# Eight-core graph network kernel, layer 3: four GpSimd tiles split into a Relu part and a product with the edges on PE

## The chip, the cores and the metric

One Trainium2 chip, eight NeuronCores. Each core computes one element of the batch of eight with the same program; nothing is exchanged between cores. The metric is the device time in microseconds of the slowest core. A core has PE (TensorE, matmuls into PSUM), DVE (VectorE), ACT (ScalarE) and POOL (GpSimd), each with its own instruction stream, ordered only by semaphores.

## What is computed

Four graph layers on x[8, 1024, 128] with one shared 0/1 adjacency; each is `x = x + layer(relu(layernorm(x)))`. The change is in the last one, attention with eight heads of 16 columns:

```python
x_proj = jnp.einsum('bnd,hdf->bhnf', x, W)
e_src = jnp.einsum('bhnf,hf->bhn', x_proj, a_src)
e_dst = jnp.einsum('bhnf,hf->bhn', x_proj, a_dst)
e = leaky_relu(e_src[..., :, None] + e_dst[..., None, :], 0.2)
e = e + (softplus(beta_tilde) * jnp.log(prior + EPS))[:, None, :, :]
e = jnp.where(adj[None, None, :, :] > 0, e, neg_inf)
attn = softmax(e, axis=-1)
h = jnp.einsum('bhij,bhjf->bhif', attn, x_proj)
out = h.transpose(0, 2, 1, 3).reshape(B, N, D) @ W_out.T
```

The kernel never forms e. Up to factors that cancel in the softmax, the exponential of leaky_relu(s_i + d_j) is `d * max(r_i, c_j)`, with r from the row's source term, c and d from the neighbour's. So an unnormalised weight is `max(r, c) * edge`, where `edge` is the masked and powered prior, and d is put into the values v3 ahead of time.

## The kernel before

Each core holds N = 1024 nodes as T = 8 blocks of 128 partitions. Layer 3 runs in two groups of four heads (g = 0, 1); a group goes through the eight neighbour blocks c. One such step is a *chunk* n = 8g + c (CHUNKS3 = 16), and a chunk has four *tiles* (n, k), k the head within its group, each 128 neighbours by 1024 rows: 64 tiles in all.

A tile needs the factor r of its head, spread over 128 partitions. PE spreads it by a matmul of 32 rows with the identity (`row_factors`, L929) into PSUM: `slot[0..2]` for k = 0, 1, 2 and the accumulator `acc` for k = 3, each followed by `r3_psum`. The order of heads is FACTORS_SPREAD = (2, 3, 0, 1, 7, 4, 5, 6).

- VectorE makes a tile in one instruction straight from PSUM (L1756): `(slot[k] max c) * edge`, into a ring of 12 buffers, in a hand-written VECTOR_ORDER: (0,2), (1,2), (0,0), (0,1), (1,0), (1,1), (2,0), and so on. From its 13th tile on it waits (`pv3_done`) until PE has summed the chunk whose tile lay in that buffer.
- [...] ScalarE therefore copies the factors of heads 3, 7, 2 and 6 to SBUF (`keep_factors`, L1210; `fac3_ready`), and makes `relu(r - c) + c` of a tile in two instructions (L1226 Relu with bias -c, then, behind a semaphore, L1227 Identity with bias c); GpSimd multiplies by the edges (L537), into a ring of 8. GpSimd has tile k = 3 of every chunk, and k = 2 too in the chunks named by SHARED: 16 + 4 = 20 tiles. VectorE has 44.

PE (from L948 on) runs the chunks in order. At the start of a group it opens the accumulator with a product of one row (`sv3` with `empty_row`, L968), for which the factor in `acc` (group 0) or the sums of the group before (group 1) must have been copied out. Then, for each chunk, once all its tiles are there, it does for both halves of 512 rows the four heads' matmuls (L975): `v3[:, c, 4g + h, :]` (32 columns) times the tile, each head into its own 32 partitions of `acc`. Three chunks before the end of group 0 (n = 5) it first spreads heads 4, 5 and 6 as VectorE frees each slot. After chunk 7 ScalarE copies the sums (`tA`, L1237), in its order behind the tiles of chunk 9. At n = 13 PE transposes group 0's sums.

The parts that the change touches: SHARED and the lists made from it, the loop over chunks in `layer3` of the tensor block, and ScalarE's loop over GpSimd's tiles.

Of the kernel before, what the change touches and what calls it, by code (L numbers as in the profile page):

```python
# [11 lines left out]
ACT = mybir.ActivationFunctionType  # L12
# [10 lines left out]
P = 128  # L23
B, N, D = 8, 1024, 128
T = N // P
HALF = 512
# [3 lines left out]
SLOT3 = 32  # L30
# [31 lines left out]

CHUNKS3 = H3 * T // 4
REFILL = 3
SHARED = (3, 5, 9, 12)
G0_DONE = 13
FACTORS_SPREAD = (2, 3, 0, 1, 7, 4, 5, 6)
ROW_TILE = 32
FACTORS_KEPT = (3, 7, 2, 6)
# [18 lines left out]
def tiles_until(order, n):  # L88

    return 1 + max(at for at, (m, _) in enumerate(order) if m <= n)  # L90
# [50 lines left out]
    "r3_psum fac3_ready v3_ready "  # L141


    "p3_ready t3_ready p3_pool pv3_done o3_ready on3_psum on3_read cn3_ready cT3_psum cT3_ready o3_psum x_done")


class Links:
# [26 lines left out]
def build(nc, a, out):  # L174
    with ExitStack() as ctx:
        def sb(name, shape, dt=F32):
            return ctx.enter_context(nc.sbuf_tensor(name, shape, dt))
# [6 lines left out]
        edge = sb("edge", [P, T, N])  # L184
# [40 lines left out]
        cn3 = hn[:]  # L225
        v3 = sb("v3", [P, T, H3, SLOT3])

        bnst = sb("bnst", [P, T, 6])
        mv = sb("mv", [P, T, 2])
        rstd, minus_half = (sb(n, [P, T]) for n in ("rstd", "minus_half"))  # L230
# [113 lines left out]
        def tile3(n, k):  # L344

            if k in by_gpsimd(n):
                return pool_ring3[POOL_ORDER.index((n, k)) % len(pool_ring3)]
            return ring3[VECTOR_ORDER.index((n, k)) % len(ring3)]


        sums3 = acc[:].rearrange("p i c -> p (i c)")
# [189 lines left out]
        def _(pe):  # L541
            mm = nc.tensor.matmul
# [330 lines left out]
            def layer3():  # L873
# [75 lines left out]
                for n in range(CHUNKS3):  # L949
                    g, c = n // T, n % T  # L950
                    if n == T - REFILL:

                        for k in range(3):
                            pe.wait_ge(S["p3_ready"], VECTOR_ORDER.index((T - 1, k)) + 1)
                            row_factors((4 + k,), slots[k:k + 1])
                    if n == G0_DONE:

                        pe.wait_ge(S["o3_ready"], 1)
                        pe.wait_ge(S["p3_ready"], VECTOR_ORDER.index((CHUNKS3 - 1, 0)) + 1)
                        transpose_blocks(sums3_nat[0], tA).then_inc(S["on3_psum"], 1)  # L960
                    if c == 0:

                        if g == 0:
                            pe.wait_ge(S["fac3_ready"], 2)
                        else:
                            pe.wait_ge(S["o3_ready"], 1)
                        for i in range(NH):
                            mm(sums3[:, i * HALF:(i + 1) * HALF], sv3[0:1, g * P:(g + 1) * P],  # L968
                               empty_row[:, i * HALF:(i + 1) * HALF], start=True, stop=False)

                    pe.wait_ge(S["p3_ready"], tiles_until(VECTOR_ORDER, n))
                    pe.wait_ge(S["p3_pool"], tiles_until(POOL_ORDER, n))
                    for i in range(NH):
                        for h in range(4):
                            last = mm(sums3[32 * h:32 * h + 32, i * HALF:(i + 1) * HALF], v3[:, c, 4 * g + h, :],  # L975
                                      tile3(n, h)[:, i * HALF:(i + 1) * HALF],
                                      start=False, stop=(c == T - 1))
                        if n == CHUNKS3 - 1 and i == 0:
                            last.then_inc(S["pv3_done"], 1)
                    last.then_inc(S["pv3_done"], 1)  # L980
# [24 lines left out]
        def _(act):  # L1005
# [183 lines left out]
            def layer3():  # L1189
# [18 lines left out]
                def keep_factors(h, src):  # L1208
                    act.wait_ge(S["r3_psum"], FACTORS_SPREAD.index(h) + 1)
                    go(fac3[h], src, ACT.Copy).then_inc(S["fac3_ready"], 1)  # L1210

                accs = acc[:].rearrange("p i c -> p (i c)")
                act.wait_ge(S["nc3_ready"], 1)
                keep_factors(3, accs)
                for n in range(CHUNKS3):
                    g, c = n // T, n % T
                    for k in by_gpsimd(n):
                        h = 4 * g + k
                        before = POOL_ORDER.index((n, k)) - len(pool_ring3)

                        if before >= 0:
                            act.wait_ge(S["pv3_done"], POOL_ORDER[before][0] + 1)

                        act.wait_ge(S["fac3_ready"], FACTORS_KEPT.index(h) + 1)
                        tile = tile3(n, k)
                        link(go(tile, fac3[h], ACT.Relu, bias=nc3[:, c, h:h + 1]))  # L1226
                        go(tile, tile, ACT.Identity, bias=c3[:, c, h:h + 1]).then_inc(S["t3_ready"], 1)  # L1227

                    if n == 1:
                        keep_factors(7, accs)  # L1230
                        act.wait_ge(S["p3_ready"], VECTOR_ORDER.index((1, 2)) + 1)
                        keep_factors(2, slot[2])
                    if n == T:
                        keep_factors(6, slot[2])
                    if n == T + 1:
                        act.wait_ge(S["pv3_done"], T)
                        go(tA[:], sums3, ACT.Copy).then_inc(S["o3_ready"], 1)  # L1237
# [590 lines left out]
```

## Time and profile before

| | |
|---|---|
| time, median of 3 runs | 287.47 us (287.3 to 287.52) |
| the profiled execution's own time | 288.15 us |
| its span, on the slowest core (core 5) | 286.3 us |
| spans of all cores | 282.5 to 286.3 us |
| layer 3's tiles on the slowest core | 220.0 to 275.8 us |

All rows below are of core 5, with times from its first instruction. L numbers are lines of the kernel before. A timeline row gives start, duration and, for merged instructions, their number; what stands in brackets is how long the engine was idle before, and what it waited for. PE is the matmul itself; DVE, ACT, POOL as above. [...]

### The profile page before, as it was taken

What the parts mean: (1) busy time and instruction counts of PE and PEld (TensorE: products, weight loads), DVE (VectorE), ACT (ScalarE), POOL (GpSimd) and SP (SyncE); (2) the same over time, 40 slices, a digit from 0 to 9 for tenths busy, and PEclk for the clock granted to TensorE, in tenths of its full rate; (3) what the DMA queues carried; (4) which work ended last, traced back from release to release, by engine and by line L of the source; (5) the groups of instructions that cost most, each with busy time, mean ns of one, the idle gap of its engine ahead of it and who ended that gap; (6) DMA issues with size and microseconds to landing.
All of it is one profiled execution on the core that took longest, in us unless ns stands there. A gap on an engine that the chain in (4) does not pass through costs nothing.

```text
span 286.3 us, 5289 instructions; the slowest of 8 cores (282.5 to 286.3 us)
## 1 busy us (share of the span) xinstructions
PE 253.0 (88%) x2011; PEld 136.7 (48%) x2011; DVE 237.5 (83%) x437; ACT 206.8 (72%) x294; POOL 186.1 (65%) x138
## 2 busy tenths in 40 slices
PE   3979889999997989879999999999997398789885
PEld 3542222223224678846767777777764122122224
DVE  3475989888998798687997999999858999999953
ACT  1354847887776798955899899887644999789921
POOL 7127175797746610139999999999620689977950
PEclk9997979999999999999999999999999669697999
DMA  4999000000000020002440000000000000000001
GB/s 120 209 326 322 25 0 2 1 0 2 0 3 1 0 76 0 2 0 78 143 149 1 2 2 2 0 2 2 3 1 0 0 2 0 0 2 0 0 2 73
DMA packets 3912, 11.15 MB, mean 39 GB/s; under 512 B 688, under 2 KB 944, under 8 KB 3888
## 3 DMA queue, kind: packets, MB, share of 16 engines
q1 hardware_dynamic: 3600, 10.16, 11.5%
q10 hardware_dynamic: 288, 0.66, 1.1%
q8 instruction: 16, 0.26, 0.4%
q14 instruction: 8, 0.07, 0.1%
HBM read 10.29 MB, written 0.52 MB: 38 GB/s over the span
## 4 chain that ended last, share of the span: by engine, by line
PE 46%; DVE 11%; ACT 6%; issue 2%; POOL 0%; DVEq 0%; ACTq 0%; POOLq 0%
PE psum L551 11%; PE acc L975 8%; PE acc L824 6%; PE psum L802 6%; DVE ring L1756 3%; PE psum L787 3%; PE acc L968 2%; DVE tiles L1756 1%; ACT edge L1104 1%; ACT edge L1098 1%; PE psum L929 1%; PE acc L847 1%; DVE ring L1605 1%; DVE hT L1756 1%; ACT tiles L1226 1%
## 5 line engine op out<-in xcount | busy, mean ns | idle before, releaser
L537 POOL TENSOR_TENSOR tiles<-tiles,edge 128x1024 f32<-128x1024 f32 x20 | 46.9, 2379 | 16.9 <-ACT tiles L1227 16.9
L1068 ACT ACTIVATE ring<-psum 128x1024 f32<-128x1024 f32 x32 | 31.1, 1021 | 18.6 <-PE psum L668 18.6
L1605 DVE CUSTOM_DVE_ANT_0 ring<-psum,maskB 128x1024 f32<-128x1024 f32 x32 | 39.0, 1217 | 0.0
L1153 ACT ACTIVATE ring<-ring,small 128x1024 f32<-128x1024 f32 x32 | 36.6, 1145 | 0.2 <-DVE small L1605 0.2
L478 POOL TENSOR_TENSOR xs<-xs,tC 128x512 f32<-128x512 f32 x13 | 20.8, 1599 | 22.4 <-DVE tC L1412 22.4
L975 PE MATMUL acc<-tiles,v 128*32 128x512 f32 x128 | 33.5, 671 | 1.2 <-POOL tiles L537 1.2
L551 PE MATMUL psum<-ident,ring 128*128 128x128 f32 x256 | 33.6, 274 | 0.0
L551 PEld LDWEIGHTS psum<-ident,ring 128*128 128x128 f32 x256 | 29.4, 140 | 5.5 <-issue 1.9
L1756 DVE SCALAR_TENSOR_TENSOR ring<-psum,vn,edge 128x1024 f32<-128x1024 f32 x24 | 29.1, 1278 | 1.6 <-issue 0.6
L498 POOL TENSOR_SCALAR maskB<-v 128x1024 bf16<-128x1024 int32 x8 | 28.9, 3637 | 2.0 <-DVE hn L1310 1.2
L1402 DVE TENSOR_SCALAR ring<-ring 128x1024 f32<-128x1024 f32 x26 | 21.8, 844 | 7.2 <-ACT ring L1068 6.8
L975 PE MATMUL acc<-ring,v 128*32 128x512 f32 x96 | 26.6, 712 | 1.1 <-DVE hT L1756 1.1
L1227 ACT ACTIVATE tiles<-tiles,vn 128x1024 f32<-128x1024 f32 x20 | 23.0, 1149 | 0.7
L409 POOL TENSOR_SCALAR rstd<-mv 128x4 f32<-128x4 f32 (+3 forms) x12 | 2.8, 234 | 31.5 <-DVE mv L1296 24.2
L802 PE MATMUL psum<-stacks 128*128 128x512 f32 x64 | 23.0, 441 | 0.1
L456 POOL TENSOR_SCALAR pair<-maskB 128x512 f32<-128x512 bf16 x6 | 15.0, 2496 | 12.0 <-DVE maskB L1330 11.9
L684 PE MATMUL acc<-ring,ones 128*32 128x512 f32 x128 | 17.9, 633 | 5.1 <-DVE ring L1399 3.1
L824 PE MATMUL acc<-pair,vn 128*32 128x128 f32 x128 | 19.8, 278 | 0.0
L660 PE MATMUL psum<-kq 32*128 32x512 f32 x128 | 19.2, 671 | 0.0
L684 PE MATMUL acc<-ring,vn 128*32 128x512 f32 x128 | 18.0, 637 | 1.1 <-DVE tC L1412 1.1
L1226 ACT ACTIVATE tiles<-pair,vn 128x1024 f32<-128x1024 f32 x16 | 18.2, 1138 | 0.0
L512 POOL TENSOR_TENSOR edge<-edge,mask 128x1024 f32<-128x1024 f32 x8 | 17.0, 2143 | 0.0
(289 smaller groups left out, 676.8 us busy)
## 6 DMA issues: line engine op xcount, KB each, us to landing
edge<-in_adjT SPq DMA_DIRECT2D x8, 512.0 KB, 13.5
v<-in_adj SPq DMA_DIRECT2D x8, 512.0 KB, 3.3
rows<-in_rows ACTq DMA_DIRECT2D x1, 640.0 KB, 9.5
xin<-in_x SPq DMA_DIRECT2D x2, 256.0 KB, 3.4
out<-xs SPq DMA_DIRECT2D x2, 256.0 KB, 2.1
wT<-in_matrices SPq DMA_DIRECT2D x1, 320.0 KB, 15.1
wT<-in_matrices SPq DMA_DIRECT2D x1, 256.0 KB, 5.5
w<-in_L_gnn_W SPq DMA_DIRECT2D x2, 64.0 KB, 14.6
```

The costliest lines, as they stand in the source:

```text
L498: pool.tensor_scalar(maskB[:, c, :], adj_stage[:, c % 2, :].bitcast(I32), 0.0, -BIG, ALU.is_equal, ALU.mult).then_inc(S["maskN_ready"], 1)
L537: pool.tensor_tensor(tile, tile, edge[:, n % T, :], ALU.mult).then_inc(S["p3_pool"], 1)
L551: last = nc.tensor.transpose(dst[:, t * P:(t + 1) * P], src[:, t * P:(t + 1) * P], ident[:])
L684: last = mm(acc[h * DH0:(h + 1) * DH0, k, :], lhs, ring[:, (2 * m + h // 2) % RING, (h % 2) * HALF:(h % 2 + 1) * HALF], start=True, stop=True)
L802: last = mm(slot[1 - w % 2][:, cs], qs[:, h, blk * P:(blk + 1) * P], ks[:, h, cs], start=True, stop=True)
L824: last = mm(ctx2_at(blk)[h * DH0:(h + 1) * DH0], vn[:, c * P + h * DH0:c * P + (h + 1) * DH0], pT[(H0 * blk + h) % PT_RING][:, c * P:(c + ...
L975: last = mm(sums3[32 * h:32 * h + 32, i * HALF:(i + 1) * HALF], v3[:, c, 4 * g + h, :], tile3(n, h)[:, i * HALF:(i + 1) * HALF], start=Fal ...
L1068: go(ring[:, u % RING, :], slot[slot0(u)], ACT.Exp, scale=SCALE).then_inc(S["e0_done"], 1)
L1153: go(ring[:, w % RING, :], ring[:, w % RING, :], ACT.Exp, scale=-1.0, bias=nm2[:, w:w + 1], accum_out=z2[:, w:w + 1]).then_inc(S["p2_ready ...
L1227: go(tile, tile, ACT.Identity, bias=c3[:, c, h:h + 1]).then_inc(S["t3_ready"], 1)
L1605: v.tensor_tensor_reduce(out=ring[:, w % RING, :], in0=slot[1 - w % 2], in1=maskB[:, w // H0, :], scale=-SCALE, scalar=-FLOOR, op0=ALU.add ...
L1756: v.scalar_tensor_tensor(out=tile3(n, k), in0=slot[k], scalar=c3[:, c, h:h + 1], in1=edge[:, c, :], op0=ALU.max, op1=ALU.mult).then_inc(S[ ...
```

## The change

Two tiles of GpSimd in each group (SPLIT3: (0,3), (1,3), (8,3), (9,3)) are made without the Identity: since `(relu(r - c) + c) * edge` is `relu(r - c) * edge + c * edge`, GpSimd multiplies only the Relu by the edges, and PE adds `(c v3) x edge` to the same sums. ScalarE makes `v3c` = c * v3 (128x32) for it. For the first tile the Relu reads the factor in `acc` itself, and the copy of that factor (`keep_factors(3, ...)`) comes behind it. SHARED gets a fifth chunk and other ones, so that GpSimd makes 21 tiles and VectorE 43; both orders follow from it.

```diff
-SHARED = (3, 5, 9, 12)
+SHARED = (3, 5, 9, 11, 13)
+SPLIT3 = ((0, 3), (1, 3), (8, 3), (9, 3))
...
+        v3_scaled = sb("v3_scaled", [P, len(SPLIT3), SLOT3])
...
+        def v3c(n, k):
+
+            return v3_scaled[:, SPLIT3.index((n, k)), :]
...
                     pe.wait_ge(S["p3_pool"], tiles_until(POOL_ORDER, n))
+                    split = [k for k in range(4) if (n, k) in SPLIT3]
+                    for k in split:
+                        pe.wait_ge(S["v3c_ready"], SPLIT3.index((n, k)) + 1)
                     for i in range(NH):
+                        for k in split:
+                            mm(sums3[32 * k:32 * k + 32, i * HALF:(i + 1) * HALF], v3c(n, k),
+                               edge[:, c, i * HALF:(i + 1) * HALF], start=False, stop=False)
                         for h in range(4):
...
                 act.wait_ge(S["nc3_ready"], 1)
-                keep_factors(3, accs)
                 for n in range(CHUNKS3):
...
-                        act.wait_ge(S["fac3_ready"], FACTORS_KEPT.index(h) + 1)
+                        if n == 0:
+                            act.wait_ge(S["r3_psum"], FACTORS_SPREAD.index(h) + 1)
+                        else:
+                            act.wait_ge(S["fac3_ready"], FACTORS_KEPT.index(h) + 1)
                         tile = tile3(n, k)
-                        link(go(tile, fac3[h], ACT.Relu, bias=nc3[:, c, h:h + 1]))
-                        go(tile, tile, ACT.Identity, bias=c3[:, c, h:h + 1]).then_inc(S["t3_ready"], 1)
+                        factor = accs if n == 0 else fac3[h]
+                        if (n, k) in SPLIT3:
+
+                            go(tile, factor, ACT.Relu, bias=nc3[:, c, h:h + 1]).then_inc(S["t3_ready"], 1)
+                            if n == 0:
+                                keep_factors(3, accs)
+                                act.wait_ge(S["v3_ready"], 1)
+                            go(v3c(n, k), v3[:, c, h, :], ACT.Copy,
+                               scale=c3[:, c, h:h + 1]).then_inc(S["v3c_ready"], 1)
+                        else:
+                            link(go(tile, factor, ACT.Relu, bias=nc3[:, c, h:h + 1]))
+                            go(tile, tile, ACT.Identity, bias=c3[:, c, h:h + 1]).then_inc(S["t3_ready"], 1)
```

## Rows read from the trace of the kernel before

**Rows 1.** The page, first part: busy us (share of the span) and instructions of each engine.
```profile
PE 253.0 (88%) x2011; PEld 136.7 (48%) x2011; DVE 237.5 (83%) x437; ACT 206.8 (72%) x294; POOL 186.1 (65%) x138
```

**Rows 2.** The chain that ended last, in order of time: start us, us, what.
```profile
220.09 1.03 ACT pair L1210
...
264.84 7.24 DVE ring L1756 x6
```

**Rows 3.** Timeline of PE: factors, one-row product, first and last passes of sums.
```profile
221.17 1.13 PE L929 MATMUL acc<-tB,ident 32*128 32x512 f32 x4 [0.36 <-ACT pair L1210]
226.66 3.77 PE L968 MATMUL acc<-maskB,vn 1*128 1x512 f32 x4 [4.37 <-ACT pair L1210]
230.37 1.08 PE L975 MATMUL acc<-ring,v 128*32 128x512 f32 x3
...
231.22 1.07 PE L975 MATMUL acc<-ring,v 128*32 128x512 f32 x3
...
235.08 0.60 PE L975 MATMUL acc<-ring,v 128*32 128x512 f32 x3
...
235.50 0.60 PE L975 MATMUL acc<-ring,v 128*32 128x512 f32 x3
...
242.35 1.13 PE L929 MATMUL psum<-tB,ident 32*128 32x512 f32 x4 [1.03 <-DVE ring L1756]
...
259.01 1.07 PE L975 MATMUL acc<-tiles,v 128*32 128x512 f32 x2
...
277.65 0.60 PE L975 MATMUL acc<-ring,v 128*32 128x512 f32 x2
```

**Rows 4.** Timeline of VectorE: the values, waits between tiles, the last tile.
```profile
218.40 1.22 DVE L1729 TENSOR_TENSOR v<-psum,vn 128x1024 f32<-128x1024 f32 x1
...
236.24 6.05 DVE L1756 SCALAR_TENSOR_TENSOR ring<-psum,vn,edge 128x1024 f32<-128x1024 f32 x5 [0.61 <-issue]
...
262.44 2.48 DVE L1756 SCALAR_TENSOR_TENSOR tiles<-psum,vn,edge 128x1024 f32<-128x1024 f32 x2 [0.43 <-PE acc L975]
...
274.48 1.28 DVE L1756 SCALAR_TENSOR_TENSOR tC<-psum,vn,edge 128x1024 f32<-128x1024 f32 x1
```

**Rows 5.** Timeline of GpSimd in layer 3: three of the four runs of products.
```profile
223.62 4.68 POOL L537 TENSOR_TENSOR tiles<-tiles,edge 128x1024 f32<-128x1024 f32 x2 [11.83 <-ACT tiles L1227]
229.82 21.07 POOL L537 TENSOR_TENSOR tiles<-tiles,edge 128x1024 f32<-128x1024 f32 x9 [1.52 <-ACT tiles L1227]
...
259.13 16.47 POOL L537 TENSOR_TENSOR tiles<-tiles,edge 128x1024 f32<-128x1024 f32 x7 [1.64 <-ACT tiles L1227]
```

**Rows 6.** Timeline of ScalarE: copy of head 7's factor, copy of group 0's sums.
```profile
225.61 1.00 ACT L1210 ACTIVATE pair<-acc 128x1024 f32<-128x1024 f32 x1
...
255.82 1.02 ACT L1237 ACTIVATE tA<-acc 128x1024 f32<-128x1024 f32 x1 [0.90 <-PE acc L975]
```

**Rows 7.** Windows: stretch, its us, busy us by engine (PE first), PEclk, DMA, GB/s.
```profile
224.40:226.60 2.20, 0.00 (x0) 0.00 (x0) 2.20 (x3) 2.17 (x4) 2.20 (x2) 0.50 0.00 0
226.70:230.30 3.60, 3.60 (x4) 1.12 (x4) 3.60 (x4) 3.57 (x4) 2.08 (x2) 0.50 0.00 0
230.40:234.60 4.20, 4.20 (x21) 0.96 (x24) 4.20 (x5) 4.13 (x5) 4.20 (x3) 0.50 0.01 4
...
244.90:249.10 4.20, 3.79 (x8) 0.73 (x8) 4.20 (x4) 2.60 (x3) 4.20 (x3) 0.50 0.00 0
249.10:251.70 2.60, 2.60 (x17) 0.61 (x19) 2.60 (x3) 2.34 (x3) 1.79 (x1) 0.50 0.00 0
...
255.80:258.50 2.70, 1.61 (x4) 0.66 (x4) 2.70 (x4) 2.65 (x3) 1.70 (x1) 1.00 0.00 0
...
259.00:261.90 2.90, 2.90 (x17) 0.79 (x20) 2.90 (x3) 2.87 (x4) 2.76 (x2) 0.50 0.00 0
```

**Rows 8.** Groups by line, ScalarE: small copies with and without a pointer operand.
```profile
L1124 ACT ACTIVATE pair<-psum,small 128x128 f32<-128x128 f32 x8 | 2.3, 381 | 0.0
...
L1206 ACT ACTIVATE vn<-vn 128x64 f32<-128x64 f32 x1 | 0.2, 240 | 0.0
```

More of the change, by code:

```diff
@@ L141 @@
     "r3_psum fac3_ready v3_ready "
-    "p3_ready t3_ready p3_pool pv3_done o3_ready on3_psum on3_read cn3_ready cT3_psum cT3_ready o3_psum x_done")
+    "p3_ready v3c_ready t3_ready p3_pool pv3_done o3_ready on3_psum on3_read cn3_ready cT3_psum cT3_ready o3_psum x_done")
 class Links:
```

## The prediction

> **What bounds the kernel now.** I read the page first: the span is 286.3 us and the busiest engine, PE, has 88% of it, so no engine is the bound throughout [rows 1]. The change touches only layer 3, from 220 us on, so next comes the chain of waits there, which runs through ScalarE, PE and VectorE in turn [rows 2]; the timelines of the engines show where each takes over. ScalarE makes its first two GpSimd tiles before it copies head 7's factor out of the accumulator, so PE idles 4.37 us until its one-row product at 226.66 [rows 3]. VectorE is nearly full: six tiles take 7.24 us and one 1.28, so the pitch is (7.24 - 1.28) / 5 = 1.19 us, 44 times, with waits of 0.61 us before 236.24 and 0.43 before 262.44 [rows 2, 4]. GpSimd makes 20 tiles at 2.35 us (16.47 / 7); its last run starts at 259.13, after ScalarE's copy of the first group's sums at 255.82, and ends at 275.60 [rows 5, 6]. VectorE's last tile ends at 275.76 [rows 4]. Both ends are level: the end hangs on two engines at once, and the tail behind them (last sums, transposes, output) is one that the change leaves alone.
>
> The span is 286.3 us, the profiled execution 288.15, the median of the three runs 287.47, so I take 0.7 us off what the profile's own clock gives.
>
> **PE's price, which decides most.** A sum of a chunk is eight matmuls (two halves, four heads), each recorded as two passes. Four heads lie on four different column tiles of the array and start together: one pass of all four takes 0.85 us at the lower clock (230.37 to 231.22) and 0.43 at the upper one (235.08 to 235.50) [rows 3]. So a chunk is 4 passes, 3.41 us or 1.71 us. The added matmul `v3c x edge` writes the column tile of head 3, which is also the one head 3's own matmul needs; it can start with heads 0 to 2, but head 3 then follows behind it. A split chunk is therefore 8 passes, and four chunks grow by 4 passes each: 1.71 us or 3.41 us. The least it could cost is nothing (third rival), the most the lower clock's price; I take the clock as it falls in these stretches.
>
> It falls badly. The granted clock was 0.50 from 224.4 until 234.6, again from 244.9 to 251.7, and from 259.0 to 261.9: the first matmuls of both groups, those that double, begin at 1.2 GHz [rows 7]. Before it rose, PE had done sums for 4.2, 2.6 and 2.9 us [rows 7].
>
> **The change part by part, first group.** ScalarE reads head 3's factor from PSUM (220.09; its copy took 1.03, and I take 1.05), then copies it (1.02), makes `v3c` (its nearest rows are 0.38 for 128 columns with a pointer and 0.24 for 64 without; I take 0.3), the Relu of (1,3) and again 0.3 [rows 2, 8]. In the kernel before, the copy at 220.09 (1.03) and four steps filled the time to 225.61, so a step is (225.61 - 221.12) / 4 = 1.12 us [rows 2, 6]; two of them, the Identities, are gone. GpSimd gets its first tile at 221.2 instead of 223.62 [rows 5]. Its third tile, behind ScalarE's copies of heads 7 and 2, comes 1.8 us earlier too (228.0, not 229.82); neither gains anything by itself, as it must wait again at the group's end for the copy of the sums [rows 5, 6]. Head 7's copy comes at 223.8 (220.09 + 1.05 + 1.03 + 0.3 + 1.12 + 0.3) instead of 225.61, 1.8 us earlier. It must still wait for PE's products of head 7, which now wait for the later first copy: 222.2 plus 1.13 is 223.3, in time [rows 3]. The two new waits cost nothing: ScalarE's for `v3` was met at 219.62 [rows 4], and PE's for `v3c` is over before the GpSimd tile that it also needs, which takes 2.35 us from the same Relu. No DMA and no queue is moved.
>
> PE's one-row product L968 thus starts at 224.85, still after the clock has fallen, and ends 3.77 us later at 228.6. Chunk 0 takes 8 passes; with the clock rising after 3.4 us (the rows say 2.6 to 4.2) that is 4 low and 4 high ones, to 233.7. Chunk 1 is 8 high ones, to 237.1 (236.7 to 237.6). In the kernel before chunk 1's sums were through at 235.50 + 0.43 = 235.93 [rows 3]. VectorE's 14th tile reuses the buffer of tile (1,2) and waits for just that: it starts at 237.4 rather than 236.24, **1.2 us later** [rows 4]. PE's 1.03 us of slack before its next factors (242.35) covers chunks 2 to 4 [rows 3]. VectorE's order up to tile (7,2) is unchanged, so that 1.2 us passes through heads 4 to 6's factors and chunks 5 to 7 to ScalarE's copy of the sums: 257.0 rather than 255.82 [rows 6].
>
> **Second group, VectorE's way.** Chunk 8 starts at 260.2 (259.01 and 1.2) [rows 3]. With 2.9 us at the lower clock as before, 3.5 passes, and 4.5 more at 0.43 they end at 265.1; VectorE, which waited for chunk 8 until 262.44, now waits until 265.2, 2.8 us behind [rows 4, 7]. It has two tiles (2.4 us) before it needs chunk 9, which is 8 high passes and ends at 268.5: another 1.0 us. One tile fewer is made there, 1.19 us. Sum: 2.8 + 1.0 - 1.2 = 2.6 us later for the last chunks.
>
> **Second group, GpSimd's way.** The chunks that give a second tile to GpSimd go from (3, 5, 9, 12) to (3, 5, 9, 11, 13), so behind ScalarE's copy of the sums GpSimd has eight tiles and not seven. The first can't start before that copy: 260.3 + 8 x 2.35 = 279.1, against 275.60 [rows 5]. Chunk 15 follows with 4 passes, 280.8, where the last passes before ended at 278.1 (277.65 and 0.43) [rows 3]. That is 2.7 us later. Both ways agree at 2.7 us, so the saved VectorE tile is worth nothing: GpSimd would be late by the 2.35 us alone. ScalarE's savings at (8,3) and (9,3) (0.8 us each) fall before its wait for the copy, where it idles 0.90 us already [rows 6].
>
> 288.15 + 2.7 - 0.7 = **290.2 us**. The bounds are 1.5 us (another core's clock rises sooner) and 4 us (it rises later in either group): 288.9 to 291.5.
>
> **Rivals.** *The clock stays low through the split chunks.* For it: a busy PE is not enough. It was busy for 3.6 us with one-row products (226.7 to 230.3) and 3.79 of 4.2 us with 32-row products (244.9 to 249.1) and the clock stayed at 0.50; it even fell at 258.5 with PE occupied by one-row products. It rose only behind sums with all four column tiles at work [rows 7]. A split chunk has head 3's column tile alone at work in half of its passes. Against it: it uses all 128 rows throughout, and five matmuls where there were four; no row shows such a mix. Price: chunks 0 and 1 take 16 x 0.853 = 13.65 us from 228.6, to 242.3, 6.3 us late; group 1 starts 6 us late and its first two chunks take 13.65 us instead of 4.9, some 8.7 more, less the tile. That is 11 to 14 us: about 300 (298 to 302).
>
> *The clock stays high, and the kernel is faster.* PE's gap before L968 shrinks from 4.37 us to 1.5. If that keeps 2.4 GHz, L968 ends at 226.6, chunks 0 and 1 at 233.4, VectorE's wait of 0.6 us goes, and if the later fall goes too, factors and chunks 5 to 7 end 2.9 us earlier. Then GpSimd ends at 259.13 - 2.9 + 18.8 = 275.0, and the end comes 1.3 us earlier: 286.2. It decides at the granted clock of 224 to 231. The trace speaks against it: the fall came at 224.4, before L968 would start even now, and behind nothing but 1.13 us of 32-row products since 221.17, which stay as they are [rows 3, 7]. [...]
>
> *The added matmuls cost nothing*, as if they ran beside the others: then GpSimd's eighth tile alone counts, 2.35 us less VectorE's and PE's gains of some 1.2, 288.6. Against it, no row has two matmuls on one column tile at once.
>
> **Chances.** Forecast 0.45, clock low throughout 0.35, matmuls free 0.07, clock high 0.08, and 0.05 for no change (gain and loss of 1.3 us cancelling). About 0.2% (0.6 us) is what a measurement here can tell. Slower 0.87, same 0.05, faster 0.08. The range reaches from the lower bound of the third rival to the upper one of the first: 288.4 to 302. The forecast's own is 288.9 to 291.5.
>
> **What would show it.** The sums' matmuls of chunks 0, 1, 8 and 9 spaced over 8 passes; VectorE's wait at 236 grown to some 1.8 us and a new one near 266; GpSimd's last run of eight tiles ending near 279; the granted clock rising near 232. If it rises only beyond 240, the first rival holds; if it is 1.00 at 226, the second. If GpSimd's last run has eight tiles and yet ends before 276, my account of its start is wrong.

## The result and the profile after

The changed kernel is slower: 291.84 us is the median of four runs (290.6 to 293.9), against 287.5 (four runs, 287.3 to 290.4) for the kernel before, measured beside it. The ratio is 1.0149, with a 95% interval of 1.011 to 1.0188. All ratios here leave out the executions in which the cores of one die ran at a lower clock, or that were over 1.5% longer than the fastest of their kernel; the trace of row_filled, an experiment below, is of one of the latter kind. The profiled execution took 290.6 us, its longest span is 288.4 us (core 3), and the kernel before had 288.15 and 286.3 (core 5).

Two kernels are compared most sharply inside layer 3, because the cores enter it at different times (VectorE's first tile starts at 216.5 to 220.0 us on the eight cores before). So I take VectorE's first tile as zero. First that row of the kernel before, and then VectorE's timeline after; in brackets stands the idle time before the row and what ended it.

```profile
220.04 7.24 DVE L1756 SCALAR_TENSOR_TENSOR ring<-psum,vn,edge 128x1024 f32<-128x1024 f32 x6 [0.43 <-PE acc L929]
```

```profile
219.72 7.24 DVE L1780 SCALAR_TENSOR_TENSOR ring<-psum,vn,edge 128x1024 f32<-128x1024 f32 x6 [0.43 <-PE acc L935]
...
236.63 6.05 DVE L1780 SCALAR_TENSOR_TENSOR ring<-psum,vn,edge 128x1024 f32<-128x1024 f32 x5 [1.33 <-issue]
...
264.46 2.48 DVE L1780 SCALAR_TENSOR_TENSOR tiles<-psum,vn,edge 128x1024 f32<-128x1024 f32 x2 [2.10 <-PE acc L987]
...
267.89 6.05 DVE L1780 SCALAR_TENSOR_TENSOR ring<-psum,vn,edge 128x1024 f32<-128x1024 f32 x5 [0.96 <-PE acc L987]
...
276.57 1.28 DVE L1780 SCALAR_TENSOR_TENSOR hT<-psum,vn,edge 128x1024 f32<-128x1024 f32 x1
280.97 0.26 DVE L1761 RECIPROCAL vn<-psum 128x16 f32<-128x16 f32 x1 [3.13 <-PE psum L557]
```

The delay is in three waits, less one tile that VectorE no longer makes. The 14th tile waits 1.33 us where it waited 0.61, the tile that needs chunk 8 summed waits 2.10 us where it waited 0.43, and the wait of 0.96 us for chunk 9 is new [rows 4]. From the first tile to the end of the last it is 277.85 - 219.72 = 58.13 us, against 55.72 before (275.76 - 220.04): 2.41 us more. To the last instruction of the core it is 66.21 and 63.80, again 2.41.

GpSimd after, and ScalarE's copy of the sums:

```profile
221.03 4.68 POOL L543 TENSOR_TENSOR tiles<-tiles,edge 128x1024 f32<-128x1024 f32 x2 [9.57 <-ACT tiles L1243]
227.39 21.03 POOL L543 TENSOR_TENSOR tiles<-tiles,edge 128x1024 f32<-128x1024 f32 x9 [1.68 <-ACT tiles L1251]
253.17 4.73 POOL L543 TENSOR_TENSOR tiles<-tiles,edge 128x1024 f32<-128x1024 f32 x2 [4.76 <-ACT tiles L1251]
259.49 18.77 POOL L543 TENSOR_TENSOR tiles<-tiles,edge 128x1024 f32<-128x1024 f32 x8 [1.59 <-ACT tiles L1251]
```

```profile
219.77 1.12 ACT L1243 ACTIVATE tiles<-acc,vn 128x1024 f32<-128x1024 f32 x1 [1.35 <-PE acc L935]
220.79 1.02 ACT L1222 ACTIVATE pair<-acc 128x1024 f32<-128x1024 f32 x1
221.69 0.32 ACT L1247 ACTIVATE v_scaled<-v,vn 128x32 f32<-128x32 f32 x1
...
223.16 1.02 ACT L1222 ACTIVATE pair<-acc 128x1024 f32<-128x1024 f32 x1
...
256.17 1.03 ACT L1261 ACTIVATE tA<-acc 128x1024 f32<-128x1024 f32 x1 [1.82 <-PE acc L987]
```

GpSimd gets its first tile 2.3 us sooner, counted from the zero (1.31 us behind it, 3.58 before), and spends the gain in a wait of 4.76 us ahead of 253.17, where it waited 1.88 before. The last run has eight tiles and ends at 278.26, 58.54 us from the zero against 55.56 [rows 5]. The copy of the sums starts at 36.45 us instead of 35.78 [rows 6].

PE's timeline after, in which L984 is the added matmul and L987 the four heads':

```profile
221.86 1.13 PE L935 MATMUL acc<-tB,ident 32*128 32x512 f32 x4 [1.37 <-ACT pair L1222]
224.23 3.34 PE L974 MATMUL acc<-maskB,vn 1*128 1x512 f32 x4 [1.25 <-ACT pair L1222]
227.50 1.06 PE L984 MATMUL acc<-edge,v_scaled 128*32 128x512 f32 x1
227.51 1.07 PE L987 MATMUL acc<-ring,v 128*32 128x512 f32 x3
...
229.21 1.06 PE L987 MATMUL acc<-tiles,v 128*32 128x512 f32 x1
229.22 1.08 PE L987 MATMUL acc<-ring,v 128*32 128x512 f32 x3
...
230.92 1.33 PE L984 MATMUL acc<-edge,v_scaled 128*32 128x512 f32 x2
232.09 0.59 PE L987 MATMUL acc<-tiles,v 128*32 128x512 f32 x1
232.09 0.63 PE L987 MATMUL acc<-ring,v 128*32 128x512 f32 x3
...
232.95 1.02 PE L984 MATMUL acc<-edge,v_scaled 128*32 128x512 f32 x2
...
259.41 1.06 PE L984 MATMUL acc<-edge,v_scaled 128*32 128x512 f32 x1
```

A column tile is here the 32 columns of PE at work (the second number of 128*32) that write one head's 32 partitions of `acc`. In the kernel before, head 3's passes have rows of their own, and the other three heads' are in [rows 3]:

```profile
230.39 1.06 PE L975 MATMUL acc<-tiles,v 128*32 128x512 f32 x1
231.24 1.06 PE L975 MATMUL acc<-tiles,v 128*32 128x512 f32 x1
...
234.66 0.59 PE L975 MATMUL acc<-tiles,v 128*32 128x512 f32 x1
235.09 0.59 PE L975 MATMUL acc<-tiles,v 128*32 128x512 f32 x1
```

So the four heads start within 0.02 us of each other (230.37 and 230.39), and the next four passes come 0.85 us later at a granted clock of 0.50 and 0.43 us later at 1.00. L975 has 256 records (128 from `tiles`, 96 from `ring`, 32 from `hT` and `tC`) for the 128 matmuls of 16 chunks, two of each.

In the changed kernel the added matmul starts with heads 0 to 2 (227.50 and 227.51), and on head 3's column tile the order is: added matmul from 227.50, head 3's own from 229.21, the second half's added matmul from 230.92, its own from 232.09, and the next chunk at 232.95. That is eight passes in 5.45 us, where a chunk had four. The windows of the same stretches (us, then busy us by engine, PE first, then PEclk) show where the clock was:

```profile
224.40:227.50 3.10, 3.10 (x4) 0.79 (x4) 3.10 (x4) 3.07 (x4) 1.42 (x2) 0.55 0.00 0
227.50:231.50 4.00, 4.00 (x18) 0.93 (x18) 4.00 (x4) 3.94 (x4) 4.00 (x2) 0.50 0.02 4
231.50:235.00 3.50, 3.50 (x24) 1.01 (x26) 3.50 (x4) 3.47 (x4) 3.50 (x3) 1.00 0.00 0
...
259.50:262.00 2.50, 2.50 (x16) 0.51 (x17) 2.50 (x3) 2.47 (x3) 2.50 (x2) 0.50 0.00 0
262.00:265.00 3.00, 3.00 (x20) 0.85 (x13) 0.90 (x2) 2.94 (x4) 3.00 (x2) 0.96 0.00 0
```

The granted clock was 0.50 when the split chunks began and rose to 1.00 while they ran, in both groups. (The traces give it as this share alone; 1.2 and 2.4 GHz are the prediction's names for 0.50 and 1.00.) In the first group it rose 11.8 us behind VectorE's first tile, where it had been 14.6 (234.64 - 220.04) [rows 7]. The cores are not alike in this: on six of the eight it rose at 11.6 to 12.3 us, on cores 1 and 6 at 14.2 and 14.1. There the 14th tile waited longer, as this row of core 1 shows:

```profile
235.54 6.05 DVE L1780 SCALAR_TENSOR_TENSOR ring<-psum,vn,edge 128x1024 f32<-128x1024 f32 x5 [2.14 <-PE acc L987]
```

### The profile page after: what moved, and what is told of

It is laid out like the page before. It is cut to its first block, busy times and chain, and to the rows that moved or that the text cites. A ratio compares the mean times of both kernels' runs of the same rounds, so it can differ in the third digit from the quotient of the medians.

```text
span 288.4 us, 5323 instructions; the slowest of 8 cores (285.2 to 288.4 us)
## 1 busy us (share of the span) xinstructions
PE 257.8 (89%) x2027; PEld 139.3 (48%) x2027; DVE 238.0 (83%) x436; ACT 205.6 (71%) x296; POOL 188.4 (65%) x139
## 4 chain that ended last, share of the span: by engine, by line
PE 62%; DVE 16%; ACT 9%; DMA 6%; issue 4%; POOL 1%; SPq 1%; DVEq 0%; ACTq 0%; POOLq 0%
PE psum L557 10%; PE acc L987 10%; PE acc L830 6%; PE psum L808 6%; PE acc L690 5%; DMA edge<-in_adjT 4%; PE psum L793 3%; PE acc L984 3%; PE psum L666 3%; ACT ring L1080 2%; PE acc L974 2%; DVE ring L1426 2%; PE psum L674 1%; DVE edge L1383 1%; DVE ring L1780 1%
## 5 line engine op out<-in xcount | busy, mean ns | idle before, releaser
L543 POOL TENSOR_TENSOR tiles<-tiles,edge 128x1024 f32<-128x1024 f32 x21 | 49.2, 2386 | 17.6 <-ACT tiles L1243 9.6
L987 PE MATMUL acc<-tiles,v 128*32 128x512 f32 x132 | 34.5, 649 | 0.0
L987 PE MATMUL acc<-ring,v 128*32 128x512 f32 x96 | 26.8, 698 | 0.8 <-DVE ring L1780 0.8
L1426 DVE TENSOR_SCALAR ring<-ring 128x1024 f32<-128x1024 f32 x26 | 23.3, 904 | 4.7 <-ACT ring L1080 4.3
L462 POOL TENSOR_SCALAR pair<-maskB 128x512 f32<-128x512 bf16 x6 | 15.3, 2555 | 11.7 <-DVE maskB L1354 11.6
L690 PE MATMUL acc<-ring,ones 128*32 128x512 f32 x128 | 17.0, 604 | 6.1 <-DVE ring L1423 3.3
L1251 ACT ACTIVATE tiles<-tiles,vn 128x1024 f32<-128x1024 f32 x17 | 19.6, 1152 | 0.6
L666 PE MATMUL psum<-kq 32*128 32x512 f32 x128 | 18.2, 640 | 0.0
L690 PE MATMUL acc<-ring,vn 128*32 128x512 f32 x128 | 16.8, 594 | 1.0 <-DVE tC L1436 1.0
L1780 DVE SCALAR_TENSOR_TENSOR tiles<-psum,vn,edge 128x1024 f32<-128x1024 f32 x12 | 14.6, 1278 | 2.1 <-PE acc L987 2.1
## 6 DMA issues: line engine op xcount, KB each, us to landing
wT<-in_matrices SPq DMA_DIRECT2D x1, 320.0 KB, 14.2
```

Source lines behind the costliest of these rows:

```text
L543: pool.tensor_tensor(tile, tile, edge[:, n % T, :], ALU.mult).then_inc(S["p3_pool"], 1)
L690: last = mm(acc[h * DH0:(h + 1) * DH0, k, :], lhs, ring[:, (2 * m + h // 2) % RING, (h % 2) * HALF:(h % 2 + 1) * HALF], start=True, stop=True)
L1426: v.tensor_scalar(tile, tile, E_LO, E_HI, ALU.max, ALU.min).then_inc(S["p0_ready"], 1)
L1780: v.scalar_tensor_tensor(out=tile3(n, k), in0=slot[k], scalar=c3[:, c, h:h + 1], in1=edge[:, c, :], op0=ALU.max, op1=ALU.mult).then_inc(S[ ...
```

## The experiments

**Theory.** The added matmuls double PE's passes in four chunks, and VectorE waits for these chunks. Beside it GpSimd has an eighth tile behind the copy of the sums. Each of the two is late by itself, so undoing one gives only part of the time back. **Rival A:** only PE's passes cost. **Rival B:** only GpSimd's share costs.

The table has all kernels. The ratio is that of whole times against the kernel before on the same chip (its medians there were 287.5 to 289.7 us, so times of different rows are not compared directly). Diffs are against the changed kernel up to the left-out matmuls, where nothing else is said, and against the kernel before after that. The other four columns are means over the eight cores of one profiled execution, in us from VectorE's first tile of layer 3: when the copy of the first group's sums starts, when VectorE's and GpSimd's last tiles end, and when the core's last instruction ends.

| kernel | ratio, 95% interval | copy | VectorE | GpSimd | end |
|---|---|---|---|---|---|
| before | 1 | 36.27 | 56.22 | 56.06 | 64.30 |
| after | 1.0149, 1.0110 to 1.0188 | 36.92 | 58.61 | 59.02 | 66.70 |
| share_only | 1.0101, 1.0062 to 1.0141 | 35.97 | 55.63 | 58.07 | 65.72 |
| splits_only | 1.0164, 1.0111 to 1.0216 | 36.63 | 59.92 | 56.37 | 68.00 |
| split_first_group | 1.0035, 0.9999 to 1.0071 | 36.60 | 57.05 | 56.38 | 65.13 |
| split_second_group | 1.0131, 1.0086 to 1.0176 | 35.96 | 58.61 | 55.71 | 66.70 |
| no_added_matmuls | 1.0056, 1.0018 to 1.0093 | 35.63 | 55.31 | 57.74 | 65.39 |
| splits_no_matmuls | 0.9963, 0.9935 to 0.9990 | 35.79 | 55.50 | 55.57 | 63.59 |
| row_moved_before | 1.0036, 1.0005 to 1.0067 | 35.55 | 56.83 | 55.28 | 64.91 |
| row_moved_after | 1.0040, 1.0010 to 1.0070 | 35.36 | 55.52 | 57.44 | 65.10 |
| row_filled | 1.0022, 0.9985 to 1.0060 | 35.78 | 57.03 | 55.50 | 65.12 |
| late_normalise | 1.0015, 0.9984 to 1.0046 | 35.98 | 54.61 | 55.79 | 63.44 |
| row_filled_late | 0.9980, 0.9947 to 1.0013 | 35.55 | 53.59 | 55.30 | 63.88 |
| share_early2 | 0.9908, 0.9871 to 0.9944 | 33.13 | 53.82 | 52.90 | 61.91 |

**The new shares alone**, a diff against the kernel before.

```diff
-SHARED = (3, 5, 9, 12)
+SHARED = (3, 5, 9, 11, 13)
```

> Theory: the change costs time by two ways that are each enough, GpSimd's eighth tile behind ScalarE's copy of the first group's sums, and PE's doubled passes in the second group. This kernel has only the first: chunks (3, 5, 9, 11, 13) give GpSimd a second tile, nothing is split. Its last run grows from seven tiles to eight (some 18.8 us), and the end comes 2.0 to 2.4 us later: 289.5 to 289.9 us. Rival A, only PE's added passes cost: VectorE has one tile fewer to make at the end, and the time stays at 287.5 or goes down to 286.3.

Layer 3 takes 65.72 us, 1.4 more than before, and the ratio lies clear of 1: rival A falls. VectorE's way is open (0.46 us for chunk 8, as before), and at the end it stands still for 5.12 us while GpSimd's eighth tile is made:

```profile
262.41 2.48 DVE L1756 SCALAR_TENSOR_TENSOR tiles<-psum,vn,edge 128x1024 f32<-128x1024 f32 x2 [0.46 <-PE acc L975]
...
280.53 0.26 DVE L1737 RECIPROCAL vn<-psum 128x16 f32<-128x16 f32 x1 [5.12 <-PE psum L551]
```

The delay in layer 3 is 1.4 and not the 2.0 to 2.4 expected. The table says why. The sums' normalisation ended its wait 3.12 us behind VectorE's last tile in the kernel before (59.34, a mean like the others, less 56.22), but only 2.70 us behind GpSimd's here (60.77 - 58.07). GpSimd alone would have ended the kernel before at 56.06 + 2.70 = 58.76, and so had 0.58 us to spare. (60.77 - 59.34 is 1.43, and with the 0.58 it is the 2.01 by which GpSimd's last tile is late.)

**The splits alone**, with the shares of before; then only those of the first group, and only those of the second:

```diff
-SHARED = (3, 5, 9, 11, 13)
+SHARED = (3, 5, 9, 12)
```

> All four splits and the factor read from PSUM, with the old shares (3, 5, 9, 12). Theory: VectorE waits some 2.8 us for chunk 8 and 1.0 for chunk 9 as after the change, and no tile is taken off it, so 3.0 to 3.8 us later: 290.5 to 291.3 us. Rival B, only GpSimd's eighth tile costs and PE's added passes hide beside it: the time goes back to 287.5 to 288.2.

```diff
-SHARED = (3, 5, 9, 11, 13)
-SPLIT3 = ((0, 3), (1, 3), (8, 3), (9, 3))
+SHARED = (3, 5, 9, 12)
+SPLIT3 = ((0, 3), (1, 3))
```

> Only tiles (0,3) and (1,3) are split, old shares. Theory by the prediction's steps: VectorE's 14th tile 0.7 to 1.2 us later, the copy of the sums and chunk 8 as much, and nothing more to catch: 288.2 to 288.7 us; less if VectorE gets part of it back in its 0.43 us wait for chunk 8, so 287.7 at the least. If the low clock of the first group spreads (a rival of the prediction), 290 or more.

```diff
-SHARED = (3, 5, 9, 11, 13)
-SPLIT3 = ((0, 3), (1, 3), (8, 3), (9, 3))
+SHARED = (3, 5, 9, 12)
+SPLIT3 = ((8, 3), (9, 3))
...
                 act.wait_ge(S["nc3_ready"], 1)
+                keep_factors(3, accs)
                 for n in range(CHUNKS3):
...
```

> Only tiles (8,3) and (9,3) are split, old shares, the first group as before the change. Theory: the first group's end doesn't move; chunk 8 takes four more passes with the clock low in part, chunk 9 four more at the upper clock, and VectorE's 0.43 us wait for chunk 8 becomes 1.5 to 2.2 us with a second wait of about 1 us behind it: 2.2 to 2.8 us later, 289.7 to 290.3 us. If rival B holds (PE's passes hidden), 287.5.

In the last kernel ScalarE copies the first factor ahead of the loop again, and all its Relus read the copies.

All four splits cost 3.70 us in layer 3, more than the whole change does (2.40), so rival B falls as well. The first group's cost 0.83 and the second's 2.40; together that is 3.2. VectorE's waits in the kernel with all four splits are those of the change, but on the profiled core with a longer one for chunk 8:

```profile
265.26 2.48 DVE L1780 SCALAR_TENSOR_TENSOR tiles<-psum,vn,edge 128x1024 f32<-128x1024 f32 x2 [3.80 <-PE acc L987]
...
268.69 2.48 DVE L1780 SCALAR_TENSOR_TENSOR ring<-psum,vn,edge 128x1024 f32<-128x1024 f32 x2 [0.96 <-PE acc L987]
```

The remaining 0.5 us comes with the clock. On three of the eight cores (3, 5 and 7) it rose in the second group only 45.4 us behind the first tile, VectorE waited these 3.80 us, and layer 3 took 68.5 to 68.6. On four it rose at 42.7 to 43.1 us, the wait was 2.1, and layer 3 took 67.3 to 67.5. (On core 4 it rose late in the first group, and layer 3 took 68.9.)

GpSimd's last tile ends at 56.37, about where it did. So here PE's passes alone set the end, by way of VectorE. The new shares, put on top, give 1.30 us back (68.00 to 66.70). Between the cores on which the clock rose early in both groups, four here and six in the changed kernel, it is 1.12 (67.35 to 66.23). That is about the one tile, 1.19 us, that VectorE is spared: it counts nearly in full as long as VectorE is the late one.

**The added matmuls left out**, with both kinds of shares:

```diff
-                        for k in split:
-                            mm(sums3[32 * k:32 * k + 32, i * HALF:(i + 1) * HALF], v3c(n, k),
-                               edge[:, c, i * HALF:(i + 1) * HALF], start=False, stop=False)
```

> The changed kernel with the matmuls of v3c and the edges left out; ScalarE's and GpSimd's work stay, so what is missing is c times the edges in the four split tiles. Theory: PE's way of the delay goes, and GpSimd's eighth tile remains, so the end falls where the kernel with the new shares alone had it: 1.4 us later than before in layer 3, 289.0 to 290.5 us, ratio near 1.007. VectorE waits no more near 264 and 268 us. Rival A, PE's passes are the whole cost: 287.5 or less. Rival B, they cost nothing: 291.5.

> The same with the old shares (3, 5, 9, 12), again without the added matmuls. Theory: with neither of the two ways left, layer 3 takes what it took before, 64.3 us on the mean of the cores (62.5 to 64.5), 3.7 us less than with the matmuls: 286.8 to 288.0 us. If ScalarE's new order or the earlier Relu cost something by itself, it is seen here as what is left over before.

This is the plainest measure of what the four splits ask of PE. With the shares of before the matmuls cost 68.00 - 63.59 = 4.41 us (3.8 on the four cores whose clock rose early), with the new shares 66.70 - 65.39 = 1.31 us. The same work has a price three times as high where nothing else is late beside it. Without them the ends are those of the theory: 65.39 with eight GpSimd tiles behind the copy (65.72 with the shares alone), 63.59 with seven. The last number is 0.7 us below the kernel before, and its ratio, 0.9963, is below 1. It is what the splits are worth without their matmuls, most likely by ScalarE's shorter way: PE's one-row product starts 4.5 us behind the first tile instead of 6.6, and VectorE's wait before its 14th tile, 0.49 to 1.36 us on the eight cores before, is under 0.3 us on all of them. So the split buys 0.7 us on ScalarE and pays for it with 4.4 on PE.

**The one-row product moved.** PE's late start on the sums stands behind VectorE's waits, so I took the product `sv3 x empty_row` from their head to behind their second chunk, in the kernel before and in the changed one.

```diff
+                    if c == 2:
+                        for i in range(NH):
+                            mm(sums3[:, i * HALF:(i + 1) * HALF], sv3[0:1, g * P:(g + 1) * P],
+                               empty_row[:, i * HALF:(i + 1) * HALF], start=False, stop=False)
...
-                        for i in range(NH):
-                            mm(sums3[:, i * HALF:(i + 1) * HALF], sv3[0:1, g * P:(g + 1) * P],
-                               empty_row[:, i * HALF:(i + 1) * HALF], start=True, stop=False)
...
-                                      start=False, stop=(c == T - 1))
+                                      start=(c == 0), stop=(c == T - 1))
```

> The kernel before, with the one-row product sv3 x empty_row taken from ahead of each group's sums to behind their second chunk (the first chunk starts the accumulation instead). Theory: PE's late sums hold VectorE in both groups (0.61 and 0.43 us); with sums starting 3.8 and some 2 to 4 us earlier both waits go and everything behind them comes earlier: 0.5 to 1.1 us faster, 286.4 to 287.0. Rival: the low clock only moves with the sums, and VectorE's waits stay: 287.5.

> The changed kernel with the one-row product moved in the same way. Theory: PE's doubled passes then fit ahead of VectorE, its waits of 1.3, 2.1 and 1.0 us shrink to little, and GpSimd's eight tiles behind the copy of the sums set the end; they start 0.5 to 1 us sooner: 0.8 to 1.5 us later than before, 288.3 to 289.3. Rival: GpSimd's share costs nothing and the end is that of VectorE: 286.5.

On the changed kernel it does as expected: the copy comes 1.56 us earlier, GpSimd's end with it, and 1.6 of the 2.4 us are back. On the kernel before my theory fell: layer 3 is longer by 0.6 us, though VectorE's two waits did go and the copy does come 0.7 us earlier. First PE's rows of the kernel before, then PE's timeline, VectorE's, and the windows of the profiled core with the product moved:

```profile
268.73 1.92 PE L975 MATMUL acc<-tiles,v 128*32 128x512 f32 x16 [1.21 <-POOL tiles L537]
270.58 1.09 PE L546 MATMUL psum<-ident,tA 128*128 128x128 f32 x8
```

```profile
271.32 3.13 PE L977 MATMUL acc<-tiles,v 128*32 128x512 f32 x16 [2.67 <-POOL tiles L537]
274.38 1.52 PE L546 MATMUL psum<-ident,tA 128*128 128x128 f32 x8
...
275.94 0.36 DVE L1739 RECIPROCAL vn<-psum 128x32 f32<-128x32 f32 x1 [1.79 <-PE psum L546]
```

```profile
269.50:271.50 2.00, 0.18 (x4) 0.19 (x8) 2.00 (x2) 2.00 (x2) 2.00 (x2) 1.00 0.00 0
271.50:273.50 2.00, 2.00 (x16) 0.43 (x8) 2.00 (x3) 1.97 (x3) 2.00 (x2) 0.60 0.00 0
273.50:275.50 2.00, 2.00 (x14) 1.12 (x7) 0.66 (x1) 1.52 (x2) 2.00 (x2) 0.55 0.00 0
```

PE, now early, is idle for 2.67 us until GpSimd's tile of chunk 12 is there. The granted clock fell behind that gap, on all eight cores 48 to 50 us behind the first tile; behind the gap of 1.21 us in the kernel before it did not (1.00 from 268.7 to 271.7). Chunk 12 took 3.13 us (1.92 before) and the transposes 1.52 (1.09), and VectorE waited 1.79 us for them at a place where it had waited for nothing. Work taken off the head came back as a low clock near the end. The changed kernel with the product moved has no such stretch: its transposes took 1.09 us.

**The gap filled.** The product goes ahead of chunk 12 instead (`if n in (2, 12)`), into that gap.

> The kernel before with the one-row product behind chunk 1 in the first group and ahead of chunk 12 in the second, where PE was idle for 2.67 us in the run that had it behind chunk 9. There the granted clock fell to 0.60 behind that gap, chunk 12 and the transposes ran slowly, and VectorE waited 1.79 us for them. Theory: the product fills the gap, the clock stays at 1.00 there, VectorE's wait for the transposes is gone, and layer 3 takes 63.2 to 63.8 us on the mean of the cores, against 64.3 before and 64.9 in that run: 286.4 to 287.2. Rival: the wait is GpSimd's tile and not the clock, and the time stays at that of the kernel with the product behind chunk 9, ratio 1.003.

My theory fell. The first rows are PE's timeline, the others its windows:

```profile
270.22 3.10 PE L977 MATMUL acc<-tiles,v 128*32 128x512 f32 x16 [0.83 <-POOL tiles L537]
```

```profile
268.00:270.00 2.00, 1.39 (x4) 0.31 (x2) 2.00 (x3) 1.97 (x3) 2.00 (x1) 1.00 0.00 0
270.00:272.00 2.00, 1.78 (x12) 0.61 (x16) 2.00 (x3) 1.97 (x3) 2.00 (x2) 0.70 0.00 0
272.00:274.00 2.00, 2.00 (x12) 0.75 (x5) 1.03 (x1) 1.91 (x2) 2.00 (x2) 0.50 0.00 0
```

The gap before the chunk shrank from 2.67 to 0.83 us, PE was busy with one-row products for 1.39 of the 2.0 us ahead of it, and the clock fell as if PE had been idle, though the gap that was left is shorter than the 1.21 us that did no harm in the kernel before. The product with one row kept the engine occupied and not its clock.

**VectorE's normalisation later.** It and the gaps about it take 1.3 us ahead of VectorE's last two tiles, but its result is wanted only by the transposes behind them.

```diff
-                    if (n, k) == (CHUNKS3 - 1, 1):
+                    if (n, k) == VECTOR_ORDER[-1]:
```

> The kernel before with VectorE's normalisation of the first group's sums behind its last tile instead of ahead of its last two. It and its gaps are 1.3 us of VectorE, which then idles 3.1 us. Theory: VectorE's last tile ends 1.3 us earlier, but GpSimd's ends where it did, level with the old end, so the gain is 0.1 to 0.3 us: 287.2 to 287.9, ratio 0.999 to 1.000. Rival: VectorE alone sets the end, 1.3 us faster, 286.2.

> Both of these edits together: the sums start earlier, no low clock near the end, and the normalisation is off VectorE's way. Theory: GpSimd's last seven tiles then set the end, and they start with the copy of the sums, 0.7 us earlier than before: layer 3 in 63.3 to 63.6 us, ratio 0.996 to 0.998. Rival: the low clock moves to yet another place, 287.5 or more.

The second of these has the one-row product ahead of chunk 12 as well. By itself the late normalisation takes 0.86 us off layer 3 (62.8 to 64.0 us on the eight cores, 63.6 to 64.9 before). Neither side had it: the gain is more than 0.3 and less than 1.3, because GpSimd was not level with VectorE but 0.58 us ahead, and because the copy happened to come 0.29 us earlier in this execution (0.58 + 0.29 is 0.87). The whole time does not resolve it (0.9984 to 1.0046), and over all executions that the ratio counts the mean span of the cores is only 0.4 us shorter than before. With the product moved too layer 3 takes 63.88: chunk 12 takes 3.13 us on PE there again, so the low clock is still there, and nothing is gained by that move.

**A better share.** GpSimd waited 1.9 us ahead of its two tiles before the copy of the sums and 1.6 us behind them. So its tile (9,2) goes to VectorE, and a tile of the first group comes to it.

```diff
-SHARED = (3, 5, 9, 12)
+SHARED = (3, 4, 6, 12)
...
-VECTOR_ORDER += [(T, 0), (T, 1), (T + 1, 0), (T + 1, 1), (T, 2)]
+VECTOR_ORDER += [(T, 0), (T, 1), (T + 1, 0), (T + 1, 1), (T, 2), (T + 1, 2)]
```

VectorE's order is written by hand, so tile (9,2) has to be added to it. This kernel has the late normalisation as well.

> The kernel before with the late normalisation and one of GpSimd's second tiles moved from the second group to the first: chunks (3, 4, 6, 12) instead of (3, 5, 9, 12), 20 tiles as before, and VectorE makes tile (9,2). Ahead of the copy of the first group's sums GpSimd has waits of 1.9 and 1.6 us and makes two tiles that nobody needs before chunks 8 and 9, so the added tile there is free, and VectorE's first group is one tile, 1.19 us, shorter. Theory: the copy of the sums comes 0.5 to 1.2 us earlier, GpSimd has seven tiles behind it as before, VectorE has one tile more there but not the normalisation: the end is 1.0 to 2.5 us earlier than before, layer 3 in 61.8 to 63.3 us, 285.0 to 286.5 us, ratio 0.991 to 0.997. Rival: VectorE or PE wait for a GpSimd tile in the first group and the copy comes no earlier, ratio 1.000 or more.

```profile
232.04 25.80 POOL L537 TENSOR_TENSOR tiles<-tiles,edge 128x1024 f32<-128x1024 f32 x11 [1.52 <-ACT tiles L1227]
258.97 16.45 POOL L537 TENSOR_TENSOR tiles<-tiles,edge 128x1024 f32<-128x1024 f32 x7 [1.13 <-ACT tiles L1227]
```

Eleven tiles in one run and seven behind the copy, where there were nine, two and seven. The copy starts at 33.13 us instead of 36.27, 2.6 times what one tile of 1.19 us explains. PE's rows tell of the rest. These are of the profiled core: a wait for GpSimd's tile ahead of chunk 4, the factors of heads 4 to 6, and the start of chunk 5.

```profile
243.94 1.03 PE L975 MATMUL acc<-tiles,v 128*32 128x512 f32 x1 [2.06 <-POOL tiles L537]
...
247.45 2.84 PE L929 MATMUL psum<-tB,ident 32*128 32x512 f32 x12
250.22 0.63 PE L975 MATMUL acc<-ring,v 128*32 128x512 f32 x3
```

In the kernel before chunk 5 began at 249.12, at the lower clock [rows 7] and 29.08 us behind the first tile, and the copy followed 6.70 us later. Here it began at 27.97 us with the clock at 1.00, and the copy followed 5.43 us later. So on these two cores about 1.1 us is the earlier start and 1.3 us the clock (three passes of 0.85 us that take 0.43); on all eight cores the stretch from 25.1 to 35.0 us was at 1.00, where the kernel before was at 0.50 until 31.4 to 33.2. PE did wait for a GpSimd tile in the first group, as the rival had it, and the copy came earlier all the same. The gain is thus in part the clock's, which I had not foreseen. GpSimd's last run starts 36.72 us behind the zero (39.09 before), and VectorE's way sets the end. Layer 3 takes 61.91 us, 2.4 less than before for both edits together, and the ratio is 0.9908 (0.9871 to 0.9944). This version beats both kernels.

## Why the prediction was right, and where it missed

The forecast was 290.2 us, with 288.4 to 302 as its range, and slower at 0.87; the median was 291.84. That is 0.3 us above the forecast's own bounds (288.9 to 291.5) and in the range only because the range reaches to the first rival's 302. The mechanism held. In the two profiled executions the difference is 2.45 us, where the forecast had 2.7; that they agree so well is in part luck, since each is one execution, and two cores of the changed kernel took 2 us more in layer 3 than the one profiled.

- **A split chunk is eight passes.** Right: 5.45 us from 227.50 to 232.95, and head 3's matmul follows the added one. The third rival, that the added matmuls cost nothing, is refuted: they cost 4.41 us with the old shares and 1.31 with the new.
- **First group.** The one-row product started 4.51 us behind VectorE's first tile, where I had 224.85 - 220.04 = 4.81. It took 3.34 us and not 3.77, since the clock fell only after it had begun (0.55 over 224.4 to 227.5). Hence the 14th tile was 0.7 us late and not 1.2, and so was the copy of the sums (0.67 us). The size was off, by 0.5 us, not the mechanism.
- **Second group, VectorE's way.** I had 2.8 us behind after the wait for chunk 8, another 1.0 for chunk 9, less 1.2 for the tile. Measured from the zero it was 2.34 (44.74 - 42.40), 0.96, and 0.9 less for the rest up to the last tile, together 2.41. The two waits came where the steps put them; the excess over the measured value is the 0.5 us carried from the first group.
- **Second group, GpSimd's way.** Eight tiles in 18.77 us, as forecast (8 x 2.35). It ends 2.98 us later than before. Behind GpSimd's last tile the sums' normalisation follows 2.70 us later, behind VectorE's 3.12: 58.54 + 2.70 = 61.24 and 58.13 + 3.12 = 61.25. Both ways end in the same instant, as forecast.
- **"Both ends are level."** This missed by a little: GpSimd had 0.58 us to spare, which is why the new shares alone cost 1.4 us in layer 3 and not 2.35. The sum had this without saying so: it let chunk 15 end 1.7 us behind GpSimd's last tile, where it had ended 2.3 us behind VectorE's, and so made 2.7 us of a GpSimd that is 3.5 us late.
- **"The saved VectorE tile is worth nothing."** True of the end that GpSimd sets, misleading otherwise: without it the splits cost 3.70 us and not 2.40. It was in the sum of VectorE's way, and there it counted.
- **Clock low throughout, about 300 us.** Refuted by the windows: from 227.5 to 231.5 there were only split sums, and the clock was 1.00 behind them. On two cores it rose some 2 us later than on the six others, which is the case of the forecast's upper bound.
- **Clock high, 286.2 us.** Refuted: PE's gap before the product did shrink from 4.37 us to 1.25, as this rival had it, and the granted clock was 0.55 from 224.4 to 227.5 all the same: it fell at 224.7 (0.88 from 224.4 to 224.8, 0.50 in the next 0.4 us), 0.5 us after the product had begun. Nor did it hold where one-row products filled the gap before chunk 12 (0.70, then 0.50).

What the steps don't explain is the difference of the medians: 4.3 us, where layer 3 grew by 2.4. The spans of the cores narrow it down. Over the four executions of the changed kernel their mean is 287.1 us, and the longest of each execution is 289.9 on average. For the kernel before, as measured beside the later runs, the two are 284.5 to 284.9 and 286.4 to 287.6, by occasion. So the mean core lost 2.1 to 2.6 us, as in layer 3, and the slowest 2.3 to 3.5. The rest can lie in the kernel before, whose median of 287.5 stands on four executions and is the lowest of its five (288.0 to 289.7 beside the later runs).

That the slowest core loses more has a visible part in the clock. The longest layer 3 of a core grew from 64.90 to 68.17 us: cores 1 and 6 took 68.2 and 68.0, the other six 66.1 to 66.4, and those two are the ones on which the clock rose at 14.2 and 14.1 us instead of 11.6 to 12.3, and the 14th tile waited 2.14 us instead of 1.3. In the kernel before it rose at 14.4 to 16.1 us on all eight. Whether the slowest core of the other executions was such a core no trace shows, and this stays open.

## What to carry to other kernels

Before work is moved from one engine to another, count it in the units in which the receiving engine is late: here the added matmuls all went to one of four column tiles that had been equally full, in the very chunks that VectorE waited for, and 0.7 us saved on ScalarE cost 4.4 on PE. Where two engines end level, relieve both or neither, and look how level they are, since 0.6 us decided what a share was worth. The free room was elsewhere: an engine that waits ahead of a barrier could take a tile there without making the whole longer, and work that nobody wants yet (the normalisation) can stand behind the last tile.

## What the hardware showed that I had not expected

**One-row products didn't hold the clock.** Ahead of chunk 12 they filled 1.39 of 2.0 us and the clock fell to 0.70 and 0.50 in the next two stretches; the same chunk took 3.10 us, as it did behind a real gap of 2.67 us (3.13), and not 1.92 as behind a gap of 1.21 us.

**When the clock rose differed from core to core, with the same program.** In one execution of the changed kernel it rose 11.6 to 12.3 us behind the first tile on six cores and 14.1 to 14.2 on two, and layer 3 took 2 us more there. A comparison of one core with one core can be wrong by as much.

**PE starts matmuls out of their order.** In the code the second half's added matmul is issued ahead of heads 0 to 2 of that half. On the profiled core the three started at 229.22, beside head 3 of the first half, and the added one at 230.92, 0.86 us after head 3's second pass had begun on its column tile (230.06): three matmuls on other column tiles started 1.70 us ahead of one that was issued before them. The next chunk's three heads didn't pass in the same way: they started at 232.09 and not at 230.92, when the last pass of heads 0 to 2 (230.07, and 0.85 us) was through. The added matmul's weights were loaded ahead of it:

```profile
230.07 0.18 PEld L984 LDWEIGHTS acc<-edge,v_scaled 128*32 128x32 f32 x1 [0.66 <-issue]
```

The load began at 230.07, while head 3's matmul ran, and the matmul started at 230.92. This order saved nothing here, since head 3's column tile has eight passes in any order.
